# Adding expert outputs to the residual in device memory with the scatters

### Which function is being tuned?

```python
x = x + attn(layernorm(x))                    # (32, 128, 128)
x = x + cross_attn(layernorm(x), ctx)
xf = layernorm(x).reshape(4096, 128)
probs = softmax(xf @ gate_w.T)                # 8 experts
top_p, top_i = top_k(probs, 2)
w = top_p / (sum(top_p) + 1e-09)
keep = rank of the token in its expert's list for this choice < 640
out = 0
for e in range(8):
    y = (silu(xf @ gate_proj_w[e].T) * (xf @ up_proj_w[e].T)) @ down_proj_w[e].T
    out = out + (w * keep, where top_i == e) * y
return x + out.reshape(32, 128, 128)
```

### Which lines change?

The expert outputs are added straight to x in device memory. The output gets 10,240 spare rows behind the 4,096 tokens (the caller cuts them off), and each slot starts with a token number of its own among those rows, so that no slot is skipped. x is stored to the output in eight parts while cross attention runs and just after it. The scatters carry an addition (`compute_op`); between the first and the second choice GpSimd waits until all scatters of the first have landed. `y_part`, its zeroing, reading back and adding on VectorE are gone. The copies of slot numbers and weights (`keep_meta`) move from GpSimd to VectorE.

```diff
-            for k in range(TOPK):
-                sp.dma_start(y_part[k].rearrange("(p j) d -> p j d", p=P),
-                             blank[:, 0:D].bitcast(F32).unsqueeze(1).to_broadcast([P, NB, D])).then_inc(y_zeroed, 16)
+            sp.wait_ge(slots_blank, 16)
+            sp.dma_start(slots.rearrange("(p j) w -> p j w", p=P)[:, :, D:ROW], spare_ids[:, :, :].bitcast(F32)).then_inc(slots_blank, 16)
+
+            def store(c):
+
+                sp.wait_ge(ca_residual, CB * c + CB)
+                sp.dma_start(out_r[:, CB * c:CB * c + CB, :], x_all[:, CB * c:CB * c + CB, :]).then_inc(stored, 16)
...
+                if b >= 8 and b % CB == 0:
+                    store((b - 8) // CB)
...
-                if l == NE + 5:
-                    wait_sent(2 * NE - 1)
-                    load_output(0)
...
-            wait_sent(UNITS_OF_ROWS - 1)
-            load_output(1)
-            for c in range(NC):
-
-                sp.wait_ge(y_added, NC + c + 1)
-                sp.dma_start(out_r[:, CB * c:CB * c + CB, :], x_all[:, CB * c:CB * c + CB, :]).then_inc(stored, 16)
...
-                nc.gpsimd.memset(blank[:, 0:D], 0).then_inc(blank_ready, 1)
-                nc.gpsimd.memset(blank[:, D:ROW], NOWHERE).then_inc(blank_ready, 1)
+                nc.gpsimd.memset(blank[:, :], 0).then_inc(blank_ready, 1)
+                nc.gpsimd.iota(spare_ids[:, :, :], pattern=[[1, SLOTS // P], [0, 2]], base=TOKENS,
+                               channel_multiplier=SLOTS // P).then_inc(blank_ready, 1)
...
+            pool.wait_ge(stored, 16 * NC)
             for n in range(UNITS_OF_ROWS):
                 l, c, e, k, first, tiles = unit_of(n)
+                if n == UNITS_OF_ROWS // TOPK:
+                    all_sent(n - 1)
                 pool.wait_ge(meta_taken, 2 * l + 2)
                 pool.wait_ge(y_ready, n + 1)
                 for j in range(tiles):
-                    nc.gpsimd.indirect_dma_start(y_part[k], bass.IndirectOffsetOnAxis(ap=slot_ids[:, l, first + j:first + j + 1], axis=0),
-                                                 y_sb[:, n % YB, j, :], None, bounds_check=TOKENS - 1,
-                                                 oob_is_err=False).then_inc(y_sent[n % YB], 16)
-                if c == 0 and l + 3 < LISTS:
-                    keep_meta(l + 3)
+                    nc.gpsimd.indirect_dma_start(out_rows, bass.IndirectOffsetOnAxis(ap=slot_ids[:, l, first + j:first + j + 1], axis=0),
+                                                 y_sb[:, n % YB, j, :], None, bounds_check=TOKENS + SLOTS - 1,
+                                                 compute_op=ALU.add).then_inc(y_sent[n % YB], 16)
+            all_sent(UNITS_OF_ROWS - 1)
...
-                if 0 <= n - 2 * NE - 7 < NC:
-                    add_output(0, n - 2 * NE - 7)
+                if c == 1 and l + 3 < LISTS:
+                    keep_meta(l + 3)
             weigh_output(UNITS_OF_ROWS - 2)
             weigh_output(UNITS_OF_ROWS - 1)
-            for c in range(NC):
...
-                add_output(1, c)
```

More of the change, by code:

```diff
@@ L194, in build @@
         blank = sb("blank", [P, ROW], I32)
+        spare_ids = sb("spare_ids", [P, SLOTS // P, 2], I32)
         rev_i = sb("rev_i", [P, NE], I32)
@@ L274, in build @@
             "p (a j d) -> p a j d", a=YB, j=3)
-        y_in = raw_gu
         bv_wide = probsT[:, 0:2, :].rearrange("p a q -> p (a q)")
@@ L284, in build @@
         slots = nc.dram_tensor("slots", (SLOTS, ROW), F32).ap()
-        y_part = [nc.dram_tensor(f"y_part{k}", (TOKENS, D), F32).ap() for k in range(TOPK)]
+        out_rows = out.rearrange("b t d -> (b t) d")
         alone = sem("alone")
@@ L305, in build @@
         weights_transposed = sem("weights_transposed"); weights_split = sem("weights_split")
-        blank_ready = sem("blank_ready"); slots_blank = sem("slots_blank"); y_zeroed = sem("y_zeroed")
+        blank_ready = sem("blank_ready"); slots_blank = sem("slots_blank")
         sa_stats = sem("sa_stats"); sa_mean_var = sem("sa_mean_var"); sa_var_eps = sem("sa_var_eps")
@@ L352, in build @@
         y_sent = [sem(f"y_sent{i}") for i in range(YB)]
-        y_loaded = [sem(f"y_loaded{i}") for i in range(NC)]; y_added = sem("y_added")
         stored = sem("stored")
         block = es.enter_context(nc.Block())
-        out_r = out.rearrange("b t d -> t b d")
+        out_r = out[0:NB, :, :].rearrange("b t d -> t b d")
         def bcast(ap, n):
@@ L406, in _ @@
                          down_proj_w.rearrange("e d h -> d e h")).then_inc(raw_experts_loaded, 16)
[L409 to L415, removed]
-                for c in range(NC):
-                    if k > 0:
-                        sp.wait_ge(y_added, c + 1)
-                    sp.dma_start(y_in[:, CB * c:CB * c + CB, :], yr[:, CB * c:CB * c + CB, :]).then_inc(y_loaded[c], 16)
+            for c in range((NB - 10) // CB + 1, NC):
+                store(c)
             sp.wait_ge(rows_scattered, 16 * NB * TOPK)
@@ L574, in cross_attention @@
                         pool.wait_ge(ff_x_split, m + 1)
-                        pool.wait_ge(slots_blank, 16)
+                        pool.wait_ge(slots_blank, 16 * 2)
                         nc.gpsimd.indirect_dma_start(slots, bass.IndirectOffsetOnAxis(ap=slot[:, m, k:k + 1], axis=0),
@@ L599, in _, with all_sent @@
             run_batches(pool, 0, NB + 6, cross_attention, range(UNITS))
[L601 to L610, removed]
+            def all_sent(last):
+                for n in range(last - YB + 1, last + 1):
+                    pool.wait_ge(y_sent[n % YB], rows_sent(n))
+            pool.wait_ge(stored, 16 * NC)
             for n in range(UNITS_OF_ROWS):
                 l, c, e, k, first, tiles = unit_of(n)
+                if n == UNITS_OF_ROWS // TOPK:
+                    all_sent(n - 1)
                 pool.wait_ge(meta_taken, 2 * l + 2)
@@ L1110, in take_rows, with keep_meta @@
                     "p (a q) -> p a q", a=2)).then_inc(xg_taken, 1)
+            def keep_meta(l):
+                k = l // NE
+                dve.wait_ge(rows_loaded[l % 3], 16 * (l // 3 + 1))
+                nc.vector.tensor_copy(slot_ids[:, l, :], rows_in[:, l % 3, :, ROW - 1 - k].bitcast(I32)).then_inc(meta_taken, 1)
+                nc.vector.tensor_copy(slot_weights[:, l, :], rows_in[:, l % 3, :, k * (ROW - 1)]).then_inc(meta_taken, 1)
             def weigh_output(n):
@@ L1122, in weigh_output @@
                                         bcast(weight, D), ALU.mult).then_inc(y_ready, 1)
[L1124 to L1128, removed]
             for e in range(4):
@@ L1133, in _ @@
             take_rows(0)
+            for l in range(3):
+                keep_meta(l)
             for n in range(UNITS_OF_ROWS):
@@ L1553 @@
         args.append(nc.dram_tensor(f"in_{name}", a.shape, mybir.dt.from_np(a.dtype), kind="ExternalInput").ap())
-    args.append(nc.dram_tensor("out_x", (NB, P, D), F32, kind="ExternalOutput").ap())
+    args.append(nc.dram_tensor("out_x", (NB + SLOTS // P, P, D), F32, kind="ExternalOutput").ap())
     build(nc, *args)
-    return run_bass_kernel_spmd(nc, [arrays], core_ids=[0]).results[0]["out_x"]
+    return run_bass_kernel_spmd(nc, [arrays], core_ids=[0]).results[0]["out_x"][0:NB]
```

### What does the profiler show before the change?

The page is one execution under the profiler, slowest core; times in us unless marked ns, Lnnn a source line. Parts: engine busy times, 40 slices in busy tenths (PEclk is TensorE's granted clock), DMA queues, the critical chain, the costliest instruction groups (busy, mean ns, idle before and its releaser), DMA issues.

```text
span 1047.5 us, 29635 instructions
## 1 busy us (share of the span) xinstructions
PE 883.1 (84%) x11543; PEld 691.4 (66%) x11543; DVE 760.8 (73%) x1899; ACT 602.6 (58%) x1391; POOL 525.6 (50%) x909
## 2 busy tenths in 40 slices
PE   5899999999999999779888888888888854777760
PEld 4688888888888888656666666666666643655550
DVE  5888888888888888467778778778778755754662
ACT  2666666666666666556666566566665533544430
POOL 4444444444444444424444764754754654466562
PEclk9999999999999999989999999999999985988995
DMA  9960000000000000000000000100104002222416
GB/s 217 166 171 2 2 2 2 3 2 2 2 2 2 2 3 1 12 12 12 12 12 13 29 26 12 33 23 16 33 22 130 25 20 76 66 76 62 141 37 174
DMA packets 54495, 43.28 MB, mean 41 GB/s; under 512 B 10004, under 2 KB 48203, under 8 KB 54357
## 3 DMA queue, kind: packets, MB, share of 16 engines
q1 hardware_dynamic: 49408, 32.94, 13.4%
q0 software_dynamic: 4608, 8.30, 2.5%
q10 hardware_dynamic: 340, 0.14, 0.1%
HBM read 21.46 MB, written 21.12 MB: 41 GB/s over the span
## 4 chain that ended last, share of the span: by engine, by line
DVE 45%; PE 27%; issue 19%; ACT 3%; another core or an unknown queue 2%; DMA 2%; SPq 1%; POOL 1%; DVEq 0%; POOLq 0%; ACTq 0%
PE ps L1168 25%; DVE nmax L1029 8%; DVE nmax L792 7%; DVE rsum L799 5%; DVE zT L825 4%; DVE kT L842 3%; DVE raw_gu L837 2%; DVE kT L929 2%; DVE q_part L929 1%; DVE rinv L802 1%; DVE xT L809 1%; DMA raw_gu<-y_part 1%; DVE w_qkv L1141 1%; DVE bst L853 1%
## 5 line engine op out<-in xcount | busy, mean ns | idle before, releaser
L1029 DVE TENSOR_REDUCE nmax<-ps 128x2 f32<-128x512 f32 x256 | 163.8, 682 | 36.6 <-PE ps L1168 35.7
L724 ACT ACTIVATE probsT<-ps 128x512 f32<-128x512 f32 x256 | 139.5, 601 | 56.7 <-PE ps L1168 54.4
L651 ACT ACTIVATE probs<-ps,nmax 128x128 f32<-128x128 f32 x512 | 143.3, 383 | 10.6 <-DVE nmax L792 10.6
L485 POOL TENSOR_TENSOR probs<-probs,rinv 128x512 f32<-128x512 f32 x128 | 133.1, 1040 | 17.8 <-DVE rinv L802 17.8
L1168 PE MATMUL ps<-probsT,va 128*32 128x128 f32 x2048 | 137.2, 276 | 5.3 <-ACT zT L729 4.8
L645 ACT COPY probsT<-ps 128x512 f32<-128x512 f32 x128 | 75.2, 588 | 98.9 <-PE ps L1219 98.8
L1168 PEld LDWEIGHTS ps<-probsT,va 128*32 128x32 f32 x2048 | 103.6, 110 | 23.4 <-issue 16.3
L616 POOL DMA_INDIRECT y_part<-wo_all,slot_ids x80 | 79.6, 995 | 62.6 <-DVE wo_all L1120 40.5
L792 DVE TENSOR_REDUCE nmax<-ps 128x4 f32<-128x512 f32 x128 | 83.5, 673 | 37.8 <-PE ps L1168 37.8
L1168 PE MATMUL ps<-xT_hi,w 128*128 128x128 f16 x1024 | 98.7, 222 | 4.9 <-DVE raw_gu L837 2.8
L1168 PE MATMUL ps<-xT_lo,w 128*128 128x128 f16 x512 | 91.3, 222 | 0.0
(11 more groups left out here) (222 smaller groups left out, 2212.7 us busy)
## 6 DMA issues: line engine op xcount, KB each, us to landing
slots<-blank SPq DMA_DIRECT2D x1, 5200.0 KB, 41.5
w<-slots SPq DMA_DIRECT2D x16, 325.0 KB
y_part<-blank SPq DMA_DIRECT2D x2, 2048.0 KB, 31.1
ctx_row<-in_ctx SPq DMA_DIRECT2D x32, 128.0 KB
raw_gu<-y_part SPq DMA_DIRECT2D x16, 256.0 KB, 4.0
out_x<-x_all SPq DMA_DIRECT2D x8, 256.0 KB, 4.3
y_part<-wo_all,slot_ids POOLq DMA_INDIRECT x80
slots<-rows,slot POOLq DMA_INDIRECT x64
```

The lines of the kernel that those rows point to most:

```text
L485: nc.gpsimd.tensor_tensor(pr, pr, bcast(rinv[:, u, :], P), ALU.mult).then_inc(sa_probs, 1)
L651: last = nc.scalar.activation(probs[:, u, i * P:(i + 1) * P], ps[u][:, i * P:(i + 1) * P], ACT.Exp, bias=nmax[:, u, i:i + 1])
L724: last = nc.scalar.activation(probsT[:, 2 * (t % 2) + a, :], ps[2 + a][:, :], ACT.Exp)
L1029: last = nc.vector.reduce_max(nmax2[:, b % 2, t:t + 2, l + a], ps[a][:, :].rearrange("p (t k) -> p t k", t=2), AX_X, negate=True)
```

### What were the times without the change?

| What | us |
|---|---|
| median of 3 runs | 1050.16 |
| the profiled execution's own time | 1049.22 |
| its span in the profile | 1047.5 |
| busy: PE / DVE / ACT / POOL | 883.1 / 760.8 / 602.6 / 525.6 |
| POOL scatters of expert outputs, 80 | 79.6 |
| POOL scatters of rows into slots, 64 | 66.4 |

### What was predicted before the run?

It took the TensorE, VectorE and ScalarE hand-overs of the expert stage and the tail behind it as the bound, GpSimd's scatters having slack: 1050.2 - 15.9 (tail) + 3 (slower landing and last issues) = 1037 us, range 1031 to 1056 us.

### What happened to the run time?

Change in run time: +1.4%.

| What | before | after |
|---|---|---|
| median, us | 1052.23 (8 runs) | 1067.29 (8 runs) |
| the profiled execution's own time, us | 1049.22 | 1066.48 |
| its span in the profile, us | 1047.5 | 1064.8 |
| busy: PE / DVE / ACT / POOL, us | 883.1 / 760.8 / 602.6 / 525.6 | 886.3 / 750.8 / 603.0 / 566.8 |

The ratio of after to before is 1.0138, with a 95% interval of 1.0119 to 1.0157: some 15 us slower, where 13 us faster was forecast.

What follows compares the result with a forecast made beforehand.

Steps and rivals of the forecast that it cites:

- the size of the addition: GpSimd's 80 scatters: reading destination rows and adding costs up to about 0.35 us more each, mostly hidden in slack.
- the strongest way to a slower kernel: Expert stage: adding scatter occupies GpSimd 1.65 us, 1.95 with gap; 80 take 156 us, time about 1060 us; slower 0.14.
- Removing the tail: Behind the last scatter: read-back, add and final store, 15.9 us, go; its landing and perhaps 1 us of closing remain.
- Moved copies: VectorE in the expert stage: gains small copies, loses sixteen adds of 0.69 us; put at 0 to 2 us gained.
- rows of free slots: Expert scatters now also move the free rows; counted within the up to 0.35 us more each, mostly hidden.
- The wait half way: GpSimd between the choices: waiting for all scatters costs about one landing, some 2 to 3 us, given back by slack.
- Start and stores: Stores during cross attention and the second small transfer at the start: off the path.

Runs made afterwards that it cites:

- stores late: The changed kernel with all eight stores of x behind cross attention, none beside it, against the kernel before: 1068.50 us against 1057.54, ratio 1.0112 (1.0093 to 1.0130).

### Why was the prediction wrong?

**The main cause.** A scatter that adds holds GpSimd for 1.55 us, one that writes for 0.97. With the gap of 0.30 us between two, 80 of them need 148 us, and the stretch in which they are issued had lasted 132.6 us. GpSimd, which had waited for VectorE before most lists, became the engine that sets the end of the expert stage: the stretch grew to 153.0 us (the 148, a pause half way, and some scatters of up to 2 us). In one profiled execution of each of the eight kernels run it lasted 132.6 to 135.3 us where the scatters write and 153.0 to 154.6 us where they add. Both directions show it in the time too. With the addition alone put into the kernel before, it became 22.2 us slower (ratio 1.0207, 1.0191 to 1.0224); with the addition alone taken out of the changed kernel, the scatter fell to 0.98 us and the kernel was 6.5 us faster than before (0.9936, 0.9920 to 0.9952).

**The failed step: the size of the addition.** The prediction worked out that GpSimd had 1.66 us for each scatter and needed 1.28, so that up to some 0.35 us more would be hidden; then it put the addition inside that slack and allowed 3 us for all of it, where the stretch grew by 20.4. The slack was right; no row gave the addition's price, and it was 0.58 us, beyond the slack by 0.2 us eighty times. The same text gave 1.65 us for an adding scatter as the strongest way to a slower kernel, with a chance of 0.14. That way came true at 1.55 us. With a threshold known so exactly and a price not known at all, the chance should have been nearer to even.

**What pressed back.** In the program VectorE writes an output buffer again only when the scatters that read it have landed, so the delay can travel up: VectorE's idle time before the multiplication by the weights rose from 34.5 to 62.1 us, where the change without the addition had 37.2. The profile puts 5.1 us of the 62.1 down to a landing and 35.0 us to nothing that it shows, so the way up is argued from the program. The line of the kernel before:

```profile
L1120 DVE TENSOR_TENSOR wo_all<-ps,slot_weights 128x384 f32<-128x384 f32 (+1 forms) x32 | 15.5, 486 | 34.5 <-remote 17.3 <-PE ps L1168 17.2
```

TensorE, VectorE and ScalarE were all busy for a smaller share of the second half of the stage. TensorE's granted clock was 0.73 from 985 to 1058 us, with PE busy for 28.2 of 73 us, against 0.86 with 33.9 of 55 us in the kernel before from 975 to 1030 us; the clock is the mean over stretches at 1.2 and 2.4 GHz, and it did not set the end, as GpSimd's scatters stood without a pause there.

**Removing the tail: right in kind, too large in size.** The prediction took 15.9 us of reading back, adding and storing away and left the landing and perhaps 1 us of closing. The stretch behind the last issue fell from 17.1 to 6.9 us, so 10.2 us were gained. The rest is mostly GpSimd's drain of its sequencer, 4.56 us, which here stands behind GpSimd's wait for the last landing. It was in the kernel before too, hidden beside the read-back. Its length depends on where it begins, so its end says more: with no wait ahead of it, it ended 6.6 us behind the end of the last issue in the kernel before and 5.0 us with the addition alone put into that; behind the wait it ended after 6.65 us in the changed kernel and 8.1 us in the change without the addition. By these single executions some 1.5 us of the end come from the wait on GpSimd, and 5 us or more would stand without it; no run moved the wait to another engine. In the change without the addition 8.4 us were left behind the last issue, a gain of 8.7 us and not 15.9, of which 6.5 us showed in the time; the other 2.2 us are no more than the 2.7 us by which the scatters' stretch varied among the kernels that write.

**Moved copies and rows of free slots.** The copies of slot numbers and weights cost VectorE 0.215 and 0.198 us each, about as on GpSimd (0.208 and 0.200), and lengthened nothing that shows: without the addition the scatters' stretch was 134.1 us with them. That is as forecast. The wait half way for all landings left GpSimd idle for 2.84 us, the 2 to 3 us forecast, but with no slack to give it back. Skipping rows of free slots while still adding left the scatter at 1.59 us on average (1.58 with all rows) and the kernel 12.0 us slower (1.0108, 1.0092 to 1.0123): the number of rows that move is not what costs.

**Start and stores.** These were called off the path, and nearly are: the new start alone cost about 1 us (1.0013, 1.0002 to 1.0023), the stores beside cross attention nothing that can be told from zero (1.0005, 0.9993 to 1.0016).

**What stays open.** Stage and tail account for 10.2 us and the start for 1, which fits the 12.0 us (free rows skipped) and 11.0 us (stores late) that two near copies of the change lost. The change itself was measured at 15 us (1.0119 to 1.0157); the further 4 us were not assigned to any part. They lie ahead of the expert stage in the profiled executions (its first list landed at 881.5 us before and 888.6 after), where executions with the unchanged start, on different chips, also differ by 7 us; and the intervals of the change and of its near copies overlap, so they may be no cost of the change at all. Nor was it shown what in the instruction takes the 0.58 us. The addition turned 32 packets a scatter into 144, so more descriptors are a likely cause, but that is argued from the count alone. GpSimd's pace did not follow the load on the transfers: the adding queue used 37.7% of the transfer engines with all rows and 30.4% with free rows skipped, and the median scatter spent 1.55 us in both.

The Trainium skill, in "DMA: Bandwidth & Descriptors", section "SWDGE vs HWDGE vs iDMA", says that GpSimd computes the descriptors of its transfers in software and that an accumulation during a transfer can be had from GpSimd alone. The trace agrees in so far as the cost shows on GpSimd, 0.58 us a scatter. The Trainium skill, in the section "Rules for kernel authors" of the same "DMA: Bandwidth & Descriptors", says that an accumulating transfer reads its destination and writes it later with nothing held in between, so that an earlier one must have landed first. That is why the wait half way stands, at 2.84 us here; no run here left it out.

### What carries over to other kernels?

Before work is moved into an operation whose price no row shows, work out how much more the engine that issues it can bear for each instruction (here 1.66 us less 1.28) and measure the price of one first, by putting that operation alone into the old kernel; here the engine was in use for three quarters of its stage, and half as much again per instruction made it the bottleneck. When a tail is removed, look for what ran hidden beside it: the gain ends at the next longest chain, here the drain of GpSimd. Rows that are skipped by the bound did not make a scatter cheaper to issue: with an addition the median was 1.55 us with rows skipped and with all rows; without one it was 0.97 us with rows skipped and 0.98 us with all.

### What did the runs show of the hardware that was not expected?

- An indirect scatter of 128 rows of 512 bytes held GpSimd 0.97 us when it wrote and 1.55 us when it added, with all rows or with free ones skipped; its packets rose from 32 to 144 and its landing, counted from the issue, from 2.18 to 3.35 us.
- At the end of the program GpSimd's sequencer drains. Where GpSimd first waited for the last landing, this ended 6.65 us behind the end of the last issue with scatters that add and 8.1 us with scatters that write (4.56 and 6.61 us of draining); where it did not wait, 5.0 and 6.6 us. The end came later behind scatters that write.
